# Layer-3 self-attention: scores of a 32-row group's four heads without query blocks, the mask as a bf16 product, three banks of scores

## The chip, the cores and the metric

The kernel runs on one core of one Trainium2 chip. The metric is the device time of one execution in microseconds (us), taken as the median of several runs. The core has five engines with queues of their own: TensorE (PE in the profile, with its weight loads in a row of their own, PEld), VectorE (DVE), ScalarE (ACT), GpSimd (POOL) and SyncE (SP, which issues transfers). Only PE computes products, and it writes them to PSUM, whose eight banks hold 512 fp32 columns each. DVE and ACT read PSUM; POOL does not take part in that here.

## The reference

The whole program is a stack of four layers, each with a cross-attention, a self-attention and a feed-forward part, on a state `x` of 2 batches x 128 tokens x 256 channels. The change lies in the self-attention of layer 3 alone. It is causal attention with 16 heads of 16 channels:

```python
    def _L3_attn_ref(x, Wq, Wk, Wv, Wo):
        ...
        scale = 1.0 / np.sqrt(DK).astype(np.float32)
        ...
        Q = split_heads(x @ Wq.T)
        K = split_heads(x @ Wk.T)
        V = split_heads(x @ Wv.T)
        S = jnp.einsum('bhqd,bhkd->bhqk', Q, K) * scale
        causal = jnp.tril(jnp.ones((t, t), dtype=bool))
        S = jnp.where(causal, S, NEG)
        P = jax.nn.softmax(S, axis=-1)
        O = jnp.einsum('bhqk,bhkd->bhqd', P, V)
        out = O.transpose(0, 2, 1, 3).reshape(b, t, D) @ Wo.T
        return out
    ...
    x = x + _L3_attn_ref(_layernorm(x, axis=-1), L3_attn_Wq, L3_attn_Wk, L3_attn_Wv, L3_attn_Wo)
```

Here `DK` is 16, so the scale is 0.25, and `NEG` is -1e30.

## The kernel before

The program runs layer part after layer part; each part is a function that writes out the order of every engine's instructions by hand, with semaphores between them. A part begins on every engine when the part before has added its result to `x`. The layer-3 self-attention is `layer_L3A`.

Its head is the layer norm: DVE takes mean and variance, POOL the inverse root (L221), DVE writes `xn` (L249), PE turns it (L279, four transposes into `bank_xT`), ACT copies it to `xT`. PE then makes the queries and keys in channel-major form (L324, each one bank: `bank_turn0` and `bank_turn1`) and the values in token-major form (L334, `bank_v`). fp32 products count as two PE instructions each, transposes as one.

The attention itself is `SmallAttention`. A unit is one batch and four consecutive heads; there are eight units, in the order of the batches. A head has only 16 of the 128 rows of `qT` and `kT`, so the products of scores take all 128 rows and a query block, in which the rows of the other heads are zero: `query_blocks` (L1508) multiplies `qT` by a 0/1 selector into eight blocks for each chunk of channels, batch 0 on DVE and batch 1 on POOL. For each unit

- PE makes four products of 128 x 128 into one of two banks of scores (L1524),
- DVE scales them and adds the mask into `self_exp` (L1582), takes the row maxima (L1586) and negates them (L1587),
- ACT takes the exponential with the negated maximum as bias, head by head (L1569),
- PE turns the four results into one of two banks (L1533), ACT copies them to `self_probsT` (L1564),
- PE reads: four products with `self_v_ones`, 17 columns wide, whose last column gives the denominator (L1543).

PE's order is written by hand: scores of unit m + 2, turn of unit m, read of unit m - 1. After the last unit of a batch DVE divides by the denominators (`finish`, L1594 and L1595). The tail turns `y` (L279), runs three idle products (L269), and makes the output product (L301), which DVE adds to `x` (L317).

Of the kernel before, what the change touches and what calls it, by code (L numbers as in the profile page):

```python
# [15 lines left out]
ALU = mybir.AluOpType  # L16
# [7 lines left out]
P = 128  # L24
# [52 lines left out]
def constants():  # L77
# [22 lines left out]
        "cos_tok": np.concatenate([cy, cy], 1), "sin_tok": np.concatenate([-sy, sy], 1),  # L100
        "eight": np.broadcast_to(np.arange(8, dtype=np.float32), (P, 8)),
# [1381 lines left out]


class SmallAttention:


    G = 4

    def __init__(self, L, width, bank_s, bank_t, bank_o, mask):  # L1490
        self.L, self.w, self.HT, self.NH = L, width, P // width, D // width
        self.bank_s, self.bank_t, self.bank_o, self.mask = bank_s, bank_t, bank_o, mask
        self.per = self.NH // self.G
        self.units = B * self.per
        self.qT, self.kT = L.sb("self_qT", [P, KC, T]), L.sb("self_kT", [P, KC, T])
        self.qd = L.sb("self_q_blocks", [P, B, KC, self.HT, P])
        self.vo = L.sb("self_v_ones", [P, B, self.NH, width + 1])
        self.e, self.pT = L.sb("self_exp", [P, 3, self.G, P]), L.sb("self_probsT", [P, 2, self.G * P])
        self.mx, self.inv = L.sb("self_minus_max", [P, 3, self.G]), L.sb("self_inv_den", [P, self.NH])
        self.s_qd, self.s_qd1, self.s_s, self.s_free, self.s_d, self.s_e, self.s_t, self.s_pT, self.s_o = (L.sem(n) for n in (  # L1500
            "q_blocks_ready", "q_blocks_of_1_ready", "self_scores_done", "self_scores_taken", "self_max_ready", "self_exp_ready",
            "self_turned", "self_probsT_ready", "self_read_step"))

    def query_blocks(self, eng, b, c, s_done):

        ht = self.HT
        sel = self.L.env.const("head16")
        eng.tensor_tensor(self.qd[:, b, c, :, :], self.qT[:, c, b * P:(b + 1) * P].unsqueeze(1).to_broadcast([P, ht, P]),  # L1508
                          sel.unsqueeze(2).to_broadcast([P, ht, P]), ALU.mult).then_inc(s_done, 1)

    def tensor(self, pe, s_vc):
        nc, G = self.L.nc, self.G

        def scores(m):
            b, g = divmod(m, self.per)
            if b == 0 and g % 2 == 0:
                pe.wait_ge(self.s_qd, g // 2 + 1)
            if b and g == 0:
                pe.wait_ge(self.s_qd1, KC)
            if m >= 2:  # L1520
                pe.wait_ge(self.s_free, m - 1)
            for h in range(G):
                c, j = divmod(g * G + h, self.HT)
                i = nc.tensor.matmul(self.bank_s[m % 2][:, h * P:(h + 1) * P], self.qd[:, b, c, j, :],  # L1524
                                     self.kT[:, c, b * P:(b + 1) * P], start=True, stop=True)
            i.then_inc(self.s_s, 1)

        def turn_exp(m):
            pe.wait_ge(self.s_e, m + 1)
            if m >= 2:  # L1530
                pe.wait_ge(self.s_pT, m - 1)
            for h in range(G):
                i = nc.tensor.transpose(self.bank_t[m % 2][:, h * P:(h + 1) * P], self.e[:, m % 3, h, :], self.L.env.const("ident"))  # L1533
            i.then_inc(self.s_t, 1)

        def read(m):
            b, g = divmod(m, self.per)
            if m == 0:
                pe.wait_ge(s_vc, 1)
            pe.wait_ge(self.s_pT, m + 1)  # L1540
            for h in range(G):
                at = (g * G + h) * (self.w + 1)
                i = nc.tensor.matmul(self.bank_o[b][:, at:at + self.w + 1], self.pT[:, m % 2, h * P:(h + 1) * P],  # L1543
                                     self.vo[:, b, g * G + h, :], start=True, stop=True)
            i.then_inc(self.s_o, 1)

        for m in range(2):
            scores(m)
        for m in range(self.units):
            if m + 2 < self.units:  # L1550
                scores(m + 2)
            turn_exp(m)
            if m:
                read(m - 1)
        read(self.units - 1)

    def scalar(self, act):
        nc = self.L.nc

        def copy(m):  # L1560
            act.wait_ge(self.s_t, m + 1)
            if m >= 2:
                act.wait_ge(self.s_o, m - 1)
            nc.scalar.activation(self.pT[:, m % 2, :], self.bank_t[m % 2][:, :], ACT.Copy).then_inc(self.s_pT, 1)  # L1564

        for m in range(self.units):
            act.wait_ge(self.s_d, m + 1)
            for h in range(self.G):
                i = nc.scalar.activation(self.e[:, m % 3, h, :], self.e[:, m % 3, h, :], ACT.Exp, bias=self.mx[:, m % 3, h:h + 1])  # L1569
            i.then_inc(self.s_e, 1)  # L1570
            if m:
                copy(m - 1)
        copy(self.units - 1)

    def vector(self, dve, chain, m):
        nc, G = self.L.nc, self.G
        b = m // self.per
        dve.wait_ge(self.s_s, m + 1)
        if m >= 3:
            dve.wait_ge(self.s_t, m - 2)  # L1580
        s = self.e[:, m % 3, :, :]
        nc.vector.scalar_tensor_tensor(out=s, in0=self.bank_s[m % 2][:, :].rearrange("p (h k) -> p h k", h=G),  # L1582
                                       scalar=self.w ** -0.5, in1=self.mask(b).unsqueeze(1).to_broadcast([P, G, P]),
                                       op0=ALU.mult, op1=ALU.add).then_inc(self.s_free, 1)
        dve.wait_ge(self.s_free, m + 1)
        chain(nc.vector.tensor_reduce(self.mx[:, m % 3, :], s, AX, ALU.max))  # L1586
        nc.vector.tensor_scalar(self.mx[:, m % 3, :], self.mx[:, m % 3, :], -1.0, None, ALU.mult).then_inc(self.s_d, 1)  # L1587

    def finish(self, dve, chain, b, y):

        nc = self.L.nc
        dve.wait_ge(self.s_o, (b + 1) * self.per)
        o = self.bank_o[b][:, 0:self.NH * (self.w + 1)].rearrange("p (h e) -> p h e", h=self.NH)
        chain(nc.vector.reciprocal(self.inv[:, :], o[:, :, self.w]))  # L1594
        return nc.vector.tensor_tensor(y[:, b, :].rearrange("p (h e) -> p h e", h=self.NH), o[:, :, 0:self.w],  # L1595
                                       self.inv[:, :].unsqueeze(2).to_broadcast([P, self.NH, self.w]), ALU.mult)
# [1586 lines left out]
def layer_L3A(env):  # L3183
# [34 lines left out]
    def _(pool):  # L3218
# [4 lines left out]
        for c in range(KC):  # L3223
            at.query_blocks(nc.gpsimd, 1, c, at.s_qd1)
# [665 lines left out]
```

## Time and profile before

| | |
|---|---|
| median of 3 runs | 1160.6 us (1160.6, 1168.58, 1158.97) |
| profiled execution, its own time | 1164.53 us |
| its span, first to last instruction | 1163.0 us |
| mean granted TensorE clock | 0.965 of full speed |
| PE busy | 1056.2 us, 91% of the span |
| layer-3 self-attention (from `x` ready to `x` ready) | 1001.7 to 1042.9 us of the span |

The profiled execution's own time is 1.5 us longer than its span, and 3.9 us over the median of the runs. All places below are in us from the start of its span. The granted clock of TensorE has two levels here, shown as 1.00 (2.4 GHz) and 0.50 (1.2 GHz); a value between them is a mean over a stretch with both.

### The profile page before, as it was taken

Reading aid. Unit: us, or ns where it says so; the run is one execution under the profiler, and the core shown is the slowest. Engines: PE = TensorE matmul, PEld = TensorE weight load, DVE = VectorE, ACT = ScalarE, POOL = GpSimd, SP = SyncE. Lnnn points to the kernel's source line nnn. Section 1 sums busy time; section 2 is a strip of 40 time slices with the busy share of each in tenths; the row PEclk is TensorE's granted clock in tenths of the full one; section 3 lists DMA queues with packets and bytes.
Section 4 is the critical chain, followed back from the end, with each engine's and each line's share of the span. In section 5 each row is a group of like instructions: output and inputs, shape, how many; then the busy total and the mean of one; then the engine's idle time right before and its main releaser. Section 6 shows DMA issues by size and latency. Waiting matters only on the chain.

```text
span 1163.0 us, 23033 instructions
## 1 busy us (share of the span) xinstructions
PE 1056.2 (91%) x9397; PEld 738.1 (63%) x9397; DVE 683.4 (59%) x1524; ACT 488.4 (42%) x1097; POOL 176.6 (15%) x176
## 2 busy tenths in 40 slices
PE   7989899998998899999999998888999961888998
PEld 6866566655886455555555665776666641776786
DVE  4544467664336867665666652646669978545333
ACT  2112156674323245555555675543445430142332
POOL 0003400000000000000000000003777774200000
PEclk9999989999999989999999999999999995987999
DMA  9311300002203100000000001103556553004661
GB/s 350 124 57 52 141 2 2 2 3 91 95 1 121 52 2 1 2 2 1 2 2 1 2 2 39 51 4 105 148 147 186 144 143 95 16 32 195 227 227 55
DMA packets 17015, 85.04 MB, mean 73 GB/s; under 512 B 3216, under 2 KB 4240, under 8 KB 13200
## 3 DMA queue, kind: packets, MB, share of 16 engines
q1 hardware_dynamic: 8720, 58.41, 13.2%
q0 software_dynamic: 8192, 25.17, 7.6%
q8 instruction: 75, 1.23, 0.4%
q14 instruction: 28, 0.23, 0.1%
HBM read 83.31 MB, written 0.26 MB: 72 GB/s over the span
## 4 chain that ended last, share of the span: by engine, by line
PE 69%; DVE 11%; POOL 10%; issue 5%; ACT 3%; DMA 1%; POOLq 0%; SPq 0%; DVEq 0%; ACTq 0%
POOL L2F_rows L2529 8%; PE L2X_bank_ring L1822 8%; PE L2X_bank_ring L1838 7%; PE L2X_bank_read L1852 6%; PE L1X_banks_scores L940 3%; PE L2X_bank_ring L3734 3%; PE L3F_bank_y L3406 3%; PE L1X_bank_proj L3684 2%; PE L1A_bank_qk L1191 2%; PE L0X_bank_moments L474 2%; PE L3F_bank_gate_up L3366 2%; PE L0X_bank_k L463 2%; PE L1X_bank_read L956 2%; PE L2X_bank_ring L3749 2%; DVE x L2765 2%
## 5 line engine op out<-in xcount | busy, mean ns | idle before, releaser
L2094 DVE TENSOR_REDUCE L2X_max_parts<-L2X_bank_ring 128x1 f32<-128x512 f32 x256 | 158.2, 683 | 83.9 <-PE L2X_bank_ring L1822 83.8
L2005 ACT ACTIVATE L2X_context_exp<-L2X_bank_ring 128x384 f32<-128x384 f32 (+1 forms) x384 | 144.0, 462 | 70.0 <-PE L2X_bank_ring L1838 67.3
L2529 POOL DMA_INDIRECT L2F_rows<-in_L2F_embed_dram,L2F_expert x128 | 133.8, 1045 | 56.2 <-issue 38.0
L1040 ACT ACTIVATE L1X_probs<-L1X_clipped,L1X_drop,L1X_keep 128x1024 f32<-128x1024 f32 x64 | 78.5, 1239 | 40.8 <-DVE L1X_clipped L1091 28.5
L1091 DVE TENSOR_SCALAR L1X_clipped<-L1X_banks_scores 128x1024 f32<-128x1024 f32 x64 | 75.4, 1220 | 32.6 <-PE L1X_banks_scores L940 29.7
L1852 PEld LDWEIGHTS L2X_bank_read<-L2X_context_exp,L2X_context_v_ones 128*32 128x32 f32 x2048 | 50.3, 109 | 44.4 <-issue 34.1
L1852 PE MATMUL L2X_bank_read<-L2X_context_exp,L2X_context_v_ones 128*32 128x128 f32 x2048 | 76.0, 278 | 1.1 <-ACT L2X_context_exp L2005 0.8
L2765 DVE SCALAR_TENSOR_TENSOR x<-L2F_rows,L2F_expert_weight,x 128x256 f32<-128x256 f32 x128 | 62.5, 488 | 4.6
L221 POOL TENSOR_TENSOR L2A_ln_var_inv_sqrt<-L2A_ln_var_plus_eps,consts 128x2 f32<-128x2 f32 x1 | 0.7, 697 | 349.3 <-DVE L2A_ln_var_plus_eps L216 349.3
L2632 ACT ACTIVATE L3X_k_features<-L2F_banks_pair 128x1024 f32<-128x1024 f32 x32 | 32.8, 1024 | 41.9 <-PE L2F_banks_pair L2400 41.9
L1822 PE MATMUL L2X_bank_ring<-L1X_kT,L2X_q_masked 32*128 32x512 f32 x224 | 47.1, 661 | 1.1 <-DVE L2X_q_masked L2121 1.1
L940 PE MATMUL L1X_banks_scores<-L1X_q_blocks,L1X_kT 32*128 32x256 f32 x512 | 37.6, 408 | 7.6 <-issue 3.4
L1838 PE MATMUL L2X_bank_ring<-L2X_q_and_max,L1X_kT 32*128 32x256 f32 (+1 forms) x384 | 41.5, 473 | 0.0
L956 PE MATMUL L1X_bank_read<-L1X_probs,L1X_v_ones 128*32 128x128 f32 x1024 | 39.8, 278 | 1.4 <-ACT L1X_probs L1040 1.4
L3542 DVE SCALAR_TENSOR_TENSOR L3F_silu<-L3F_tanh,L3F_bank_gate_up 128x192 f32<-128x192 f32 x17 | 6.0, 354 | 57.9 <-ACT L3F_tanh L3466 57.9
L956 PEld LDWEIGHTS L1X_bank_read<-L1X_probs,L1X_v_ones 128*32 128x32 f32 x1024 | 24.5, 109 | 24.2 <-issue 21.6
L463 PE MATMUL L0X_bank_k<-slot,ctxT 128*128 128x256 f32 x128 | 32.2, 397 | 6.0 <-DMA ctxT<-in_ctxT_dram 6.0
L269 PE MATMUL L2F_bank_sim<-consts 128*128 128x128 f32 x52 | 9.4, 358 | 30.9 <-DVE L2F_z L2752 30.9
L2400 PE MATMUL L2F_banks_pair<-slot,L3X_kT 64*128 64x256 f32 x256 | 36.3, 402 | 0.8 <-ACT L3X_kT L2591 0.8
L2750 DVE TENSOR_TENSOR L2F_rows<-L2F_rows,L2F_h 128x1024 f32<-128x1024 f32 (+1 forms) x17 | 19.8, 1162 | 28.3 <-DMA L2F_rows<-in_L2F_embed_dram,L2F_expert 28.1
L2413 PE MATMUL L2F_bank_sim<-slot,ctxT 128*128 128x256 f32 x128 | 36.2, 405 | 0.0
L2424 PEld LDWEIGHTS L2F_bank_sim<-L3X_k_features,L3X_v_ones 128*34 128x34 f32 x512 | 25.8, 111 | 15.8 <-issue 15.8
(668 smaller groups left out, 2162.4 us busy)
## 6 DMA issues: line engine op xcount, KB each, us to landing
L3F_expert_weights<-in_L3F_experts_dram SPq DMA_DIRECT2D x16, 1280.0 KB, 5.7
L0X_tokens<-in_L0X_tokens_dram SPq DMA_DIRECT2D x8, 512.0 KB, 15.1
ctxT<-in_ctxT_dram SPq DMA_DIRECT2D x7, 512.0 KB, 13.8
slot<-in_L1A_dram SPq DMA_DIRECT2D x1, 3584.0 KB, 11.6
slot<-in_L0F_dram SPq DMA_DIRECT2D x1, 3072.0 KB, 11.3
slot<-in_L1A_groups_dram SPq DMA_DIRECT2D x2, 1536.0 KB, 8.0
slot<-in_L2A_dram SPq DMA_DIRECT2D x1, 3072.0 KB, 11.8
slot<-in_L2F_dram SPq DMA_DIRECT2D x1, 2476.5 KB, 8.9
```

What stands on the lines that cost most here:

```text
L463: m = nc.tensor.matmul(bank_k[i % 3][:, u * D:(u + 1) * D], env.ctx(k, b, 2 * t + u), wk[:, k, :], start=(k == 0), stop=(k == KC - 1))
L940: i = nc.tensor.matmul(pair_s[(2 * n + r // 2) % NPAIR][:, at:at + 2 * P], kT[b][lo:lo + 32, c, t * P:(t + 1) * P], rhs, start=True, stop= ...
L956: i = nc.tensor.matmul(bank_o[32 * j:32 * j + 32, col:col + P], vop[:, t, h * VW:h * VW + 32], pr[:, u % NP, at:at + P], start=(t == 0 and ...
L1040: nc.scalar.activation(pr[:, u % NP, :], sc[:, u % NP, :], ACT.Exp, bias=drop[:, n:n + 1], scale=keep[:, n:n + 1]).then_inc(s_p, 1)
L1091: nc.vector.tensor_scalar(sc[:, u % NP, :], pair_s[u % NPAIR][:, :], CLIP, -CLIP, ALU.min, ALU.max).then_inc(s_cl, 1)
L1822: nc.tensor.matmul(bank[:, :], qm[32 * g:32 * g + 32, b, c, j, :], cT[s % SETS][32 * g:32 * g + 32, blk * 512:(blk + 1) * 512], start=True ...
L1838: nc.tensor.matmul(bank[:, 0:width(s)], cT[s % SETS][32 * g:32 * g + 32, t * P:(t + 1) * P], qx[32 * g:32 * g + 32, s % 2, 0:width(s)], st ...
L1852: i = nc.tensor.matmul(bank_o[32 * g:32 * g + 32, j * P:(j + 1) * P], cvp[:, t, h * VW:h * VW + 32], ex[:, n % NE, g, j * P:(j + 1) * P], ...
L2005: nc.scalar.activation(ex[:, n % NE, g, 0:width(s)], bank_of(s_e, done(n) + g + 1)[:, 0:width(s)], ACT.Exp, scale=SCALE).then_inc(s_e, 1)
L2094: nc.vector.tensor_reduce(parts[:, j, g, blk:blk + 1], bank_of(s_ft, n)[:, :], AX, ALU.max).then_inc(s_ft, 1)
L2529: pool.indirect_dma_start(out=rows[:, r, k, :], out_offset=None, in_=env.dram["L2F_embed"], in_offset=bass.IndirectOffsetOnAxis(idx[:, b, ...
L2765: i = nc.vector.scalar_tensor_tensor(out=env.x[:, b, :], in0=rows[:, r, k, P:EMB], scalar=wt[:, m % 3, k:k + 1], in1=env.x[:, b, :], op0=A ...
```

## The change

`SmallAttention` goes, and `layer_L3A` holds everything. Names that are new: `qz` (`q_of_twin`) are the queries, scaled by 0.25, in two copies: heads come in twins of 16 rows within each group of 32 rows, and copy `u` has zeros in the rows of the other twin. A constant `quarter_of_twin`, two columns, makes it. A unit is now one batch and one of the four 32-row groups, with the four heads that lie there (two chunks of channels, two twins). A product of scores contracts 32 rows, not 128. Before the four products of a unit, one bf16 product of the identity with the mask, broadcast over the four heads, fills the bank (512 columns), and the scores are accumulated onto it. POOL makes the two bf16 operands. There are three banks of scores, the third being `bank_x`. The queries go through `bank_o`, the keys through `bank_t`, one chunk in each bank. DVE takes the maxima from PSUM, negated in the same instruction; ACT takes the exponential from PSUM; the copy of the turned probabilities moves from ACT to DVE, the copy of the values from DVE to ACT. PE's order becomes: three masked scores first, then turn of unit n, masked scores of unit n + 3, read of unit n - 1. The reads are the same instructions as before.

```diff
+    bank_s = [L.bank(f"scores{j}") for j in range(2)] + [bank_x]
+    bank_t, bank_o = ([L.bank(f"{n}{j}") for j in range(2)] for n in ("turn", "read"))
+    bank_q, bank_k = bank_o, bank_t
...
-    at = SmallAttention(L, 16, bank_s, bank_t, bank_o, lambda b: env.const("causal"))
+    units = [(b, r) for b in range(B) for r in range(P // RG)]
...
+    def heads(r):
+
+        return [(8 * c + 2 * r + u, c, u) for c in range(KC) for u in range(2)]
...
+        def masked_scores(n):
+            b, r = units[n]
+            bank, lo = bank_s[n % NS], RG * r
+            if n >= NS:
+                pe.wait_ge(s_e, n - NS + 1)
+            nc.tensor.matmul(bank[:, :].rearrange("p (h k) -> p h k", h=G), ident16[:, :],
+                             causal16[:, :].unsqueeze(1).to_broadcast([P, G, P]), start=True, stop=False, skip_group_check=True)
+            for j, (h, c, u) in enumerate(heads(r)):
+                i = nc.tensor.matmul(bank[:, j * P:(j + 1) * P], qz[lo:lo + RG, u, c, b * P:(b + 1) * P],
+                                     kT[lo:lo + RG, c, b * P:(b + 1) * P], start=False, stop=True, skip_group_check=True)
+            i.then_inc(s_s, 1)
...
-        pe.wait_ge(s_kc, 1)
-        at.tensor(pe, s_vc)
+        pe.wait_ge(s_mask, 2)
+        pe.wait_ge(s_q0, 2)
+        pe.wait_ge(s_q1, 2)
+        pe.wait_ge(s_kc, KC)
+        for n in range(NS):
+            masked_scores(n)
+        pe.wait_ge(s_vc, 1)
+        for n in range(NU):
+            turn_exp(n)
+            if n + NS < NU:
+                masked_scores(n + NS)
+            if n:
+                read(n - 1)
+        read(NU - 1)
...
+        nc.gpsimd.tensor_copy(ident16[:, :], env.const("ident")).then_inc(s_mask, 1)
+        nc.gpsimd.tensor_copy(causal16[:, :], env.const("causal")).then_inc(s_mask, 1)
         L.clear_previous(pool)
-        pool.wait_ge(s_qc, 1)
-        for c in range(KC):
-            at.query_blocks(nc.gpsimd, 1, c, at.s_qd1)
...
-        nc.scalar.activation(at.kT[:, :, :].rearrange("p c t -> p (c t)"), bank_t[1][:, :], ACT.Copy).then_inc(s_kc, 1)
-        at.scalar(act)
+        act.wait_ge(s_q, 2)
+        for u in range(2):
+            nc.scalar.activation(qz[:, u, 1, :], bank_q[1][:, 0:T], ACT.Copy, scale=twin[:, u:u + 1]).then_inc(s_q1, 1)
+        act.wait_ge(s_k, 2)
+        nc.scalar.activation(kT[:, 1, :], bank_k[1][:, 0:T], ACT.Copy).then_inc(s_kc, 1)
+        act.wait_ge(s_v, 1)
+        nc.scalar.activation(vo[:, :, :, 0:HW], bank_v[:, :].rearrange("p (b h e) -> p b h e", b=B, h=NH), ACT.Copy).then_inc(s_vc, 1)
+        for n in range(NU):
...
+                i = nc.scalar.activation(e[:, n % 3, j, :], bank_s[n % NS][:, j * P:(j + 1) * P], ACT.Exp, bias=nmx[:, n % 3, j:j + 1])
...
+        for u in range(2):
+            nc.vector.tensor_scalar(qz[:, u, 0, :], bank_q[0][:, 0:T], twin[:, u:u + 1], None, ALU.mult).then_inc(s_q0, 1)
...
+            nc.vector.tensor_reduce(nmx[:, n % 3, :], bank_s[n % NS][:, :].rearrange("p (h k) -> p h k", h=G), AX, ALU.max,
+                                    negate=True).then_inc(s_m, 1)
...
+        for n in range(NS):
+            maxima(n)
+        for n in range(NU):
+            copy(n)
+            if n + NS < NU:
+                maxima(n + NS)
+            if n == NU // B + 1:
+                divide(0)
```

On PE, from the product of the values to the first two reads, the rows before are these; `x4` counts products, `turn` is the bank of the turned exponentials.

```order
L334 MATMUL L3A_bank_v<-slot0,L3A_xT 128x256 x4
L1524 MATMUL L3A_bank_scores0<-L3A_self_kT,L3A_self_q_blocks 128x128 x4
L1524 MATMUL L3A_bank_scores1<-L3A_self_kT,L3A_self_q_blocks 128x128 x4
L1524 MATMUL L3A_bank_scores0<-L3A_self_kT,L3A_self_q_blocks 128x128 x4
L1533 MATMUL L3A_bank_turn0<-consts,L3A_self_exp 128x128 x4
L1524 MATMUL L3A_bank_scores1<-L3A_self_kT,L3A_self_q_blocks 128x128 x4
L1533 MATMUL L3A_bank_turn1<-consts,L3A_self_exp 128x128 x4
L1543 MATMUL L3A_bank_read0<-L3A_self_v_ones,L3A_self_probsT 128x17 x4
L1524 MATMUL L3A_bank_scores0<-L3A_self_kT,L3A_self_q_blocks 128x128 x4
```

On PE, the same place in the changed kernel:

```order
L335 MATMUL L3A_bank_v<-slot0,L3A_xT 128x256 x4
L3114 MATMUL L3A_bank_scores0<-L3A_causal_bf16,L3A_ident_bf16 128x512
L3117 MATMUL L3A_bank_scores0<-L3A_kT,L3A_q_of_twin 128x128 x4
L3114 MATMUL L3A_bank_scores1<-L3A_causal_bf16,L3A_ident_bf16 128x512
L3117 MATMUL L3A_bank_scores1<-L3A_kT,L3A_q_of_twin 128x128 x4
L3114 MATMUL L3A_bank_xT<-L3A_causal_bf16,L3A_ident_bf16 128x512
L3117 MATMUL L3A_bank_xT<-L3A_kT,L3A_q_of_twin 128x128 x4
L3133 MATMUL L3A_bank_turn0<-consts,L3A_exp 128x128 x4
L3114 MATMUL L3A_bank_scores0<-L3A_causal_bf16,L3A_ident_bf16 128x512
L3117 MATMUL L3A_bank_scores0<-L3A_kT,L3A_q_of_twin 128x128 x4
L3133 MATMUL L3A_bank_turn1<-consts,L3A_exp 128x128 x4
```

Every group of scores has a mask product ahead of it, and three groups stand ahead of the first turn in both kernels; the scores now follow a turn instead of a read.

On PE, the end of the attention before, from the last scores on:

```order
L1524 MATMUL L3A_bank_scores1<-L3A_self_kT,L3A_self_q_blocks 128x128 x4
L1533 MATMUL L3A_bank_turn1<-consts,L3A_self_exp 128x128 x4
L1543 MATMUL L3A_bank_read1<-L3A_self_v_ones,L3A_self_probsT 128x17 x4
L1533 MATMUL L3A_bank_turn0<-consts,L3A_self_exp 128x128 x4
L1543 MATMUL L3A_bank_read1<-L3A_self_v_ones,L3A_self_probsT 128x17 x4
L1533 MATMUL L3A_bank_turn1<-consts,L3A_self_exp 128x128 x4
L1543 MATMUL L3A_bank_read1<-L3A_self_v_ones,L3A_self_probsT 128x17 x8
```

On PE, the end of the attention in the changed kernel, likewise from the last scores on:

```order
L3117 MATMUL L3A_bank_scores1<-L3A_kT,L3A_q_of_twin 128x128 x4
L3140 MATMUL L3A_bank_read0<-L3A_v_ones,L3A_probsT 128x17 x4
L3133 MATMUL L3A_bank_turn1<-consts,L3A_exp 128x128 x4
L3140 MATMUL L3A_bank_read1<-L3A_v_ones,L3A_probsT 128x17 x4
L3133 MATMUL L3A_bank_turn0<-consts,L3A_exp 128x128 x4
L3140 MATMUL L3A_bank_read1<-L3A_v_ones,L3A_probsT 128x17 x4
L3133 MATMUL L3A_bank_turn1<-consts,L3A_exp 128x128 x4
L3140 MATMUL L3A_bank_read1<-L3A_v_ones,L3A_probsT 128x17 x8
```

The stretch behind the last scores is the same three turns and the reads, with one group of reads more.

## Rows read from the trace of the kernel before

**Rows 1.** The page: the chain that ended last, by engine.

```profile
PE 69%; DVE 11%; POOL 10%; issue 5%; ACT 3%; DMA 1%; POOLq 0%; SPq 0%; DVEq 0%; ACTq 0%
```

**Rows 2.** The chain of waits, layer-3 self-attention: start us, us, what.

```profile
1010.40 4.06 DVE L3A_self_q_blocks L1508 x2
...
1016.62 1.29 ACT L3A_self_exp L1569 x4
...
1021.08 0.99 PE L3A_bank_scores L1524 x8
1022.07 0.44 PE L3A_bank_turn L1533 x4
1022.51 0.80 PE L3A_bank_read L1543 x8
...
1033.70 3.29 PE L3A_bank_read L1543 x16
...
1037.79 1.11 PE L3A_bank_xT L279 x4
1038.90 1.28 PE L3A_bank_v L269 x6
```

**Rows 3.** The timeline of PE: start us, us, [idle before <-releaser].

```profile
1004.77 0.66 PE L279 MATMUL L3A_bank_xT<-consts,L3A_xn 128*128 128x128 f32 x4 [1.11 <-DVE L3A_xn L249]
...
1013.08 1.95 PE L1524 MATMUL L3A_bank_scores<-L3A_self_kT,L3A_self_q_blocks 128*128 128x128 f32 x16
1015.81 1.13 PE L1524 MATMUL L3A_bank_scores<-L3A_self_kT,L3A_self_q_blocks 128*128 128x128 f32 x8 [0.78 <-DVE L3A_self_exp L1582]
1017.95 0.66 PE L1533 MATMUL L3A_bank_turn<-consts,L3A_self_exp 128*128 128x128 f32 x4 [1.01 <-ACT L3A_self_exp L1569]
...
1027.60 1.14 PE L1524 MATMUL L3A_bank_scores<-L3A_self_kT,L3A_self_q_blocks 128*128 128x128 f32 x8
...
1031.39 0.66 PE L1533 MATMUL L3A_bank_turn<-consts,L3A_self_exp 128*128 128x128 f32 x4 [1.42 <-ACT L3A_self_exp L1569]
```

**Rows 4.** Busy time in stretches: PE, PEld, DVE, ACT, POOL, granted clock, DMA.

```profile
1030.00:1032.00 2.00, 0.61 (x5) 0.55 (x6) 1.49 (x4) 1.94 (x6) 0.00 (x0) 1.00 0.00 0
1032.00:1034.00 2.00, 1.90 (x16) 1.74 (x16) 0.00 (x0) 1.74 (x6) 0.00 (x0) 0.93 0.01 4
1034.00:1036.00 2.00, 2.00 (x11) 2.00 (x11) 0.00 (x0) 0.33 (x1) 0.00 (x0) 0.50 0.00 0
```

**Rows 5.** Groups of instructions, 1003.5 to 1040.5: xcount | busy us, mean ns | idle before.

```profile
L1569 ACT ACTIVATE L3A_self_exp<-L3A_self_exp,L3A_self_minus_max 128x128 f32<-128x128 f32 x32 | 10.2, 391 | 8.1 <-DVE L3A_self_minus_max L1587 8.1
...
L1586 DVE TENSOR_REDUCE L3A_self_minus_max<-L3A_self_exp 128x4 f32<-128x512 f32 x8 | 5.5, 686 | 0.3
...
L1564 ACT ACTIVATE L3A_self_probsT<-L3A_bank_turn 128x512 f32<-128x512 f32 x8 | 4.6, 580 | 0.3 <-PE L3A_bank_turn L1533 0.3
```

**Rows 6.** The chain of waits in layer-2 cross-attention: products on one or four 32-row groups.

```profile
448.84 0.44 PE L2X_bank_ring L1784 x4
...
454.13 1.07 PE L2X_bank_ring L1822 x8
455.20 1.91 PE L2X_bank_ring L3734 x4
457.12 0.64 PE L2X_bank_ring L1838 x8
...
470.28 0.86 PE L2X_bank_ring L1838 x8
```

**Rows 7.** One line, L1784: weight loads, ns min/median/max; rows*columns, moving shape.

```profile
L1784 PEld LDWEIGHTS L2X_bank_ring<-L2X_self_kT,L2X_q_masked x128: 181/187/328, 408.7 to 707.5; 32*128 32x128 f32 x128
```

**Rows 8.** The chain of waits in layer 3's experts: bf16 products (192 columns), then fp32.

```profile
1075.06 1.10 PE L3F_bank_gathered L3355 x12
1076.15 1.85 PE L3F_bank_y L3406 x8
```

**Rows 9.** Groups on POOL: the nearest operation to its new copies.

```profile
L802 POOL TENSOR_TENSOR L0F_w_b<-L0F_w_a 128x256 f32<-128x256 f32 x4 | 2.9, 737 | 0.0
```

More of the change, by code:

```diff
@@ L1482, in layer_L1F @@
     L.close()
[L1485 to L1596, printed above, removed]
@@ L3186, in layer_L3A @@
     wq, wk, wv = (w(n).rearrange("p (k n) -> p k n", k=KC) for n in ("Wq", "Wk", "Wv"))
+    NH, HW, G, RG = 16, 16, 4, 32
     bank_x, bank_v = L.bank("xT"), L.bank("v")
-    bank_s, bank_t, bank_o = ([L.bank(f"{n}{j}") for j in range(2)] for n in ("scores", "turn", "read"))
+    bank_s = [L.bank(f"scores{j}") for j in range(2)] + [bank_x]
+    bank_t, bank_o = ([L.bank(f"{n}{j}") for j in range(2)] for n in ("turn", "read"))
+    bank_q, bank_k = bank_o, bank_t
     head = Head(L, bank_x)
@@ L3206, in _, with project_chunks, turn_exp, read @@
         L.begin(pe)
+        def masked_scores(n):
[9 more added lines that the diff above has]
+            i.then_inc(s_s, 1)
+        def project_chunks(banks, wt, s_done):
+            for c in range(KC):
+                for k in range(KC):
+                    i = nc.tensor.matmul(banks[c][:, 0:T], wt[:, k, c * P:(c + 1) * P], head.xT[:, k, :],
+                                         start=(k == 0), stop=(k == KC - 1))
+                i.then_inc(s_done, 1)
+        def turn_exp(n):
+            pe.wait_ge(s_e, n + 1)
+            if n >= 2:
+                pe.wait_ge(s_pT, n - 1)
+            for j in range(G):
+                i = nc.tensor.transpose(bank_t[n % 2][:, j * P:(j + 1) * P], e[:, n % 3, j, :], env.const("ident"))
+            i.then_inc(s_t, 1)
+        def read(n):
+            b, r = units[n]
+            pe.wait_ge(s_pT, n + 1)
+            for j, (h, c, u) in enumerate(heads(r)):
+                i = nc.tensor.matmul(bank_o[b][:, h * (HW + 1):(h + 1) * (HW + 1)], pT[:, n % 2, j * P:(j + 1) * P], vo[:, b, h, :],
+                                     start=True, stop=True)
+            i.then_inc(s_o, 1)
         env.wait_weights(pe, "L3A")
@@ L3238, in _, with maxima, copy, divide @@
         chain = Chain(dve, s_chain)
[L3239 removed]
+        nc.vector.memset(vo[:, :, :, HW:HW + 1], 1.0)
         head.vector(dve, chain)
         dve.wait_ge(s_q, 1)
[L3242 to L3252 removed]
+        for u in range(2):
+            nc.vector.tensor_scalar(qz[:, u, 0, :], bank_q[0][:, 0:T], twin[:, u:u + 1], None, ALU.mult).then_inc(s_q0, 1)
+        dve.wait_ge(s_k, 1)
+        nc.vector.tensor_copy(kT[:, 0, :], bank_k[0][:, 0:T]).then_inc(s_kc, 1)
+        def maxima(n):
+            dve.wait_ge(s_s, n + 1)
+            if n >= 3:
+                dve.wait_ge(s_e, n - 2)
+            nc.vector.tensor_reduce(nmx[:, n % 3, :], bank_s[n % NS][:, :].rearrange("p (h k) -> p h k", h=G), AX, ALU.max,
+                                    negate=True).then_inc(s_m, 1)
+        def copy(n):
+            dve.wait_ge(s_t, n + 1)
+            if n >= 2:
+                dve.wait_ge(s_o, n - 1)
+            nc.vector.tensor_copy(pT[:, n % 2, :], bank_t[n % 2][:, :]).then_inc(s_pT, 1)
+        def divide(b):
+            dve.wait_ge(s_o, (b + 1) * NU // B)
+            o = bank_o[b][:, 0:NH * (HW + 1)].rearrange("p (h e) -> p h e", h=NH)
+            chain(nc.vector.reciprocal(inv[:, :], o[:, :, HW]))
+            nc.vector.tensor_tensor(y[:, b, :].rearrange("p (h e) -> p h e", h=NH), o[:, :, 0:HW],
+                                    inv[:, :].unsqueeze(2).to_broadcast([P, NH, HW]), ALU.mult).then_inc(tail.s_y, 1)
+        for n in range(NS):
[6 more added lines that the diff above has]
+                divide(0)
+        divide(1)
         tail.vector(dve, chain)
```

35 lines of the change are left out of this document (18 added, 17 removed).

## The prediction

> **What bounds the kernel now.** I read the chain that ended last first, by engine: PE carries 69% of it [rows 1]. Then the same chain inside the layer-3 self-attention, in order of time [rows 2]. Its start is not PE: DVE spends 4.06 us on the query blocks of batch 0, and the first exponentials run at 1016.62 only. From 1018 to 1027.8 the chain is PE alone: scores 0.99, turn 0.44, read 0.80, together 2.23 us for a unit. The timeline of PE [rows 3] shows what the DVE work costs PE: it starts the first scores at 1013.08, as soon as its projections are done, then waits 0.78 and 1.01 us, and starts the first turn at 1017.95. It waits once more, 1.42 us before the turn at 1031.39. The stretches with the granted clock [rows 4] show a third cost: up to 1032 the clock is 1.00, from 1032 to 1034 it is 0.93 in the mean, so it fell at about 1033.7 (x at 1.00 and 2 - x at 0.50 give 0.93 for x = 1.72), and from 1034 to 1036 it is 0.50, which is 1.2 GHz. So PE's rows there cost double: 16 read instructions take 3.29 us [rows 2], where 8 took 0.80 in the middle of the loop.
>
> So this part has three prices: PE's work, 2.2 us a unit; some 3.2 us of waits of PE; and a slow clock from 1033.7 on.
>
> **The change, part by part.** The sum runs over PE, from 1013.08 on.
>
> Up to there nothing moves. The projections are the same products in the same order, now one chunk to a bank. POOL's two copies to bf16 hold 128 elements a row; the nearest row is an operation of 256 elements in 0.74 us [rows 9], so both are done within 1.5 us of the inverse root, and PE asks for them some 8 us later, behind its projections. If that cover were gone they would cost those 1.5 us once. The copies of queries and keys (four on DVE and ACT, each half as wide as the one of 0.58 us in [rows 5]) lie beside the key and value projections in the same way; the last one starts when the keys are done, and PE then has the values to make, eight instructions of 256 columns, 1.7 us by the slope of [rows 6] below.
>
> The products of scores keep their number: eight instructions a unit. That 32 rows in place of 128 make them neither shorter nor longer is read from layer 2, where `self_scores` (L1784) does the same thing, fp32 products of 32 rows and 128 columns, several heads in one row group: four instructions take 0.44 us on the chain [rows 6], 0.11 each. The middle of the loop here has 0.99 for eight, with the change from reads in it; I take 8 x 0.11 = 0.89.
>
> What the trace prices besides is the passage between full products and products of 32 rows. In layer 2 [rows 6] the group of L1838, which comes behind products of another height, takes 0.64 us with 256 columns and 0.86 with 384. So 128 columns are worth 0.22, and 0.64 less two of these leaves 0.20 that do not depend on the width. The way back costs as much: L3734, four products of 512 columns behind L1822's 32 rows, takes 1.91, and four times 0.43 (1.07 less 0.20 for L1822's two passes of 512) is 1.72. So a passage costs 0.20 us in either direction, and the change makes two for each unit, 16 in all. No unit made one before.
>
> The mask product is bf16 with 512 columns. Twelve bf16 products of 192 columns take 1.10 [rows 8], at most 0.092 each, 0.083 if 0.1 of it is the entry; 512 columns are then 0.22 to 0.245. I take 0.22. What a bf16 product does to the fp32 work behind it is not seen apart from the passage: L3406 behind the bf16 group has 1.85 for eight products of 256 columns, 1.72 by the slope above, so 0.12 more. I take it as covered by the passage, since both are a wait for the array; the upper bound is 0.12 for each of eight units on top, and as much on the way from a turn to a mask, 1.9 us in all. Nothing excludes that the whole entry is a little less, so below I allow 0.3.
>
> *Start.* Three masked units are 3 x (0.22 + 0.20 + 0.89 + 0.20) = 4.53 us, so PE could turn at 1017.61. Are the first exponentials there? Unit 0 is done at about 1014.55; the maximum is a reduction of 512 columns, 0.69, and four exponentials take 1.29 [rows 2, 5]: 1016.6. Yes, with 1 us to spare. So the early start on DVE is worth 0.34 us (1017.95 to 1017.61), since PE's own list has grown to fill the gap.
>
> *Loop.* From the first turn PE has eight turns and reads, 8 x (0.44 + 0.89) = 10.64, and five masked units, 5 x 1.51 = 7.55. Together 18.19: PE would be free at 1035.80, and the last read, whose results take some 0.15 to land, done at 1035.95. A unit with masked scores costs 2.84 us where it cost 2.23. Beside that DVE has a reduction and a copy a unit, 0.69 and 0.58 to 0.69, and ACT 1.29, so neither comes near PE. PE does not wait in this loop; in particular the 1.42 us are gone, because the third bank puts the scores three units ahead of their turn.
>
> *End.* At full clock the old loop had ended about 1.5 us earlier than it did: sixteen reads cost 3.29 where two groups of eight cost 1.6 to 1.8. Does the clock fall again? What PE did before it fell, from the last scores (1027.60) on, was turns, reads of 17 columns and one wait. What it did after it fell, from 1034 to 1036, was reads alone, busy 2.00 of 2.00 us, and the clock stayed at 0.50 [rows 4]. So being busy with reads does not raise it, and the new order has the same stretch behind its last scores, three turns and five groups of reads, 5.8 us from about 1030.0 on. I take the same fall at 1033.7. Then 2.1 us of work are left, mostly the last sixteen reads, and take 3.29/1.78 as long, 3.85 us: the last read is done at 1037.7, where it was done at 1036.99. The tail follows at the same clock as before.
>
> The sum: 0.7 us later, on a profiled execution of 1164.5. Behind this part comes the expert layer, whose work shifts as a whole. Against the median of the runs shown, 1160.6, that is 1161.3, and I predict 1161. As a balance: PE's waits of 0.78, 1.01 and 1.42 go, with the array running empty and filling again around each, some 4 us; 8 x 0.22 = 1.8 of masks and 16 x 0.20 = 3.2 of passages come.
>
> **Rivals.**
>
> *The clock stays up.* For it: the old stretch held an idle wait of 1.42 us, the new one has none, and the fall may come a little later than PE's last read. Against it: the stretch from 1034 to 1036, full of reads without a rise. Price: the reads end at 1035.95 in place of 1036.99, 1.04; the four transposes of the tail take 0.66 as at 1004.77 [rows 3], not 1.11, 0.45; its six idle instructions half of 1.28 [rows 2], 0.6; and the output product some 0.1. Together 2.2 faster: 1158.4.
>
> *The weight loads come into the open.* All four products of a unit sit in the same row group. If a load could not run while a product of its group runs, each of the 64 instructions would take its load on top. A load has 0.187 us in the profile [rows 7], of which half is latency that a queue overlaps, so at least 0.11 each, 7.1 us in all, and slower than before: 1168.4. It decides from the first 0.01 us that a load sticks out, since PE waits for nothing else. Against it: the four instructions in 0.44 of [rows 6] hold their loads of the same group already.
>
> This is also a rule of the Trainium skill ("TensorE: Matmul & The Clock Gate", Part 3, The mechanism: weight loads overlap running products only when the row group differs). By that rule the result would be the 1168.4; L1784's row disagrees with it, and I go by the row.
>
> *The entries add up.* Mask, passage and bf16 each with an entry of its own, up to 1.9 us by the bounds above, and what of it falls behind 1033.7 costs nearly double: about 3 us over my sum, 1164. For it: no row shows the three together. The clock could also fall earlier in the new stretch, which starts some 1.4 us later than the old one but has less idle; 2 us earlier would cost 1.7.
>
> **How the numbers follow.** The forecast (the same within a microsecond or two) gets 0.6, the clock 0.17, the entries 0.15, the loads 0.05, anything else 0.03. The likeliest is 1161. The range reaches from the clock's 1158.4 to the entries' 1164; single runs shown of one kernel lie from 1159.0 to 1168.6, so a median of a few has some 1.5 us of its own on either side: 1157 to 1166. About 1%, 11.6 us, is what a measurement of this kernel can tell from no change. The whole part is 41 us long, and no case above moves it by that much: faster 0.01, same 0.97, slower 0.02.
>
> **What would show it.** In the profile after: PE's first scores still at 1013, and its first turn at about 1017.6 without a wait for ACT; eight score instructions in 0.9 us, with 0.2 us between mask and scores and between scores and what follows; a unit of about 2.8 us in the middle of the loop; no wait of PE of over 0.3 us up to the last read; the clock at 0.50 from some point behind the last scores. It would be wrong if score instructions stand 0.2 us apart, if PE waits for DVE or ACT inside the loop, or if the clock holds through the last sixteen reads.

## The result and the profile after

Measured in turn with the kernel before, the changed kernel takes 1176.26 us (median of 10 executions, 1170.13 to 1180.25) against 1164.02 (10 executions, 1158.97 to 1168.58): a ratio of 1.0115, 95% interval 1.0089 to 1.0141. It is slower by a little over 1%. The forecast was 1161 with a range of 1157 to 1166, so it missed. It had started from 1160.6 for the kernel before, which took 1164.02 here: 3.4 us of the miss are that, and the change itself is worth 12.2, where 0.7 was forecast.

The 22 executions of the changed kernel on record, with those of the first experiment, fall into two groups, five at 1167.2 to 1170.1 us and 17 at 1173.9 to 1181.7; the profiled one read here, 1169.42, is of the first group, and the one read in the first experiment is of the second. The executions of one kernel also begin this part up to some 5 us apart, so I compare single executions inside the part: from the first of its four transposes of `xn` to the first product behind x. Before, that is from 1004.77 [rows 3] to 1043.02, 38.25 us. The timeline of PE has there, beside the end of the part, the projections of queries and keys (start us, us, what):

```profile
1006.11 5.41 PE L324 MATMUL L3A_bank_turn<-L3A_xT,slot 128*128 128x256 f32 x16 [0.69 <-ACT L3A_xT L261]
...
1043.02 1.80 PE L269 MATMUL L3F_bank_xT_and_hiddenT<-consts 128*128 128x128 f32 x14 [0.87 <-DVE x L317]
```

In the changed kernel it is from 1004.71 to 1049.08, 44.37 us.

The timeline of PE in the changed kernel, answering to [rows 3]:

```profile
1004.71 0.66 PE L280 MATMUL L3A_bank_xT<-consts,L3A_xn 128*128 128x128 f32 x4 [1.10 <-DVE L3A_xn L250]
...
1006.06 1.99 PE L3124 MATMUL L3A_bank_read<-L3A_xT,slot 128*128 128x256 f32 x8 [0.69 <-ACT L3A_xT L262]
1007.89 1.89 PE L3124 MATMUL L3A_bank_turn<-L3A_xT,slot 128*128 128x256 f32 x8
...
1011.34 0.38 PE L3114 MATMUL L3A_bank_scores<-L3A_causal_bf,L3A_ident_bf 128*128 128x512 bf16 x1
1011.65 1.15 PE L3117 MATMUL L3A_bank_scores<-L3A_kT,L3A_q_of_twin 32*128 32x128 f32 x8
...
1015.54 0.66 PE L3133 MATMUL L3A_bank_turn<-consts,L3A_exp 128*128 128x128 f32 x4
...
1017.92 0.38 PE L3114 MATMUL L3A_bank_scores<-L3A_causal_bf,L3A_ident_bf 128*128 128x512 bf16 x1
...
1020.70 0.38 PE L3114 MATMUL L3A_bank_xT<-L3A_causal_bf,L3A_ident_bf 128*128 128x512 bf16 x1
...
1023.79 1.76 PE L3117 MATMUL L3A_bank_scores<-L3A_kT,L3A_q_of_twin 32*128 32x128 f32 x8
1025.48 1.89 PE L3140 MATMUL L3A_bank_read<-L3A_v_ones,L3A_probsT 128*128 128x17 f32 x8
...
1028.66 2.07 PE L3117 MATMUL L3A_bank_scores<-L3A_kT,L3A_q_of_twin 32*128 32x128 f32 x8
...
1049.08 1.80 PE L270 MATMUL L3F_bank_xT_and_hiddenT<-consts 128*128 128x128 f32 x14 [0.87 <-DVE x L318]
```

No row from 1011.34 to the last read gives an idle time. In mid loop a unit takes 1020.70 - 1017.92 = 2.78 us. Then the same eight score instructions, 1.15 us until then, take 1.76 and 2.07, and the reads 1.89. The granted clock says why. The stretches of the changed kernel, cut where it falls (us, busy time of PE, granted clock, DMA share, GB/s), answering to [rows 4]:

```profile
1011.34:1024.17 12.83, 12.83 (x91) 1.00 0.01 1
1024.17:1042.42 18.25, 17.44 (x80) 0.50 0.00 0
```

PE is busy for 12.83 of 12.83 us, and behind that stretch the clock is at 1.2 GHz, while the seventh of the eight units gets its scores. Before, it fell at 1033.7, behind the last scores. The chain of waits shows a unit at either level (start us, us, what), answering to [rows 2]:

```profile
1018.09 0.22 PE L3A_bank_scores L3114
1018.30 1.08 PE L3A_bank_scores L3117 x8
1019.39 0.99 PE L3A_bank_read L3140 x8
1020.38 0.48 PE L3A_bank_turn L3133 x4
...
1028.30 0.43 PE L3A_bank_scores L3114
1028.73 2.00 PE L3A_bank_scores L3117 x8
1030.73 1.82 PE L3A_bank_read L3140 x8
1032.55 0.93 PE L3A_bank_turn L3133 x4
```

The first four pieces add up to 2.77 us, the last four to 5.18. DVE and ACT are far from being the bound; in the groups of instructions that answer to [rows 5], the exponentials wait for the maxima and the maxima for PE (busy us, mean ns, idle before):

```profile
L3190 ACT ACTIVATE L3A_exp<-L3A_bank_scores,L3A_minus_max 128x128 f32<-128x128 f32 x24 | 6.8, 368 | 9.5 <-DVE L3A_minus_max L3210 9.5
...
L3210 DVE TENSOR_REDUCE L3A_minus_max<-L3A_bank_scores 128x4 f32<-128x512 f32 x6 | 4.1, 692 | 8.3 <-PE L3A_bank_scores L3117 8.3
```

So the theory to test is this: products that contract 32 rows, issued one behind the other in one row group, keep PE busy but do not hold its clock. Its rivals: the added work on PE itself (passages, masks), and the short breaks at each passage as what lets the clock fall.

### The profile page after: what moved, and what is told of

Read it like the earlier page. It is cut to its first block, busy times and chain, and to the rows that moved or that the text cites. A ratio compares the mean times of both kernels' runs of the same rounds, so it can differ in the third digit from the quotient of the medians.

```text
span 1167.6 us, 23039 instructions
## 1 busy us (share of the span) xinstructions
PE 1062.7 (91%) x9405; PEld 742.6 (64%) x9405; DVE 678.2 (58%) x1515; ACT 484.5 (41%) x1092; POOL 170.6 (15%) x176
## 4 chain that ended last, share of the span: by engine, by line
PE 70%; DVE 11%; POOL 9%; issue 5%; ACT 2%; DMA 2%; POOLq 0%; SPq 0%; DVEq 0%; ACTq 0%
PE L2X_bank_ring L1708 7%; POOL L2F_rows L2415 7%; PE L2X_bank_ring L1724 7%; PE L2X_bank_read L1738 6%; PE L1X_banks_scores L941 3%; PE L2X_bank_ring L3716 3%; PE L3F_bank_y L3388 3%; DVE x L2651 2%; PE L1A_bank_qk L1192 2%; PE L0X_bank_k L464 2%; PE L0X_bank_moments L475 2%; PE L1X_bank_proj L3666 2%; PE L3F_bank_gate_up L3348 2%; PE L1X_bank_read L957 2%; PE L2X_bank_ring L3731 2%
```

## The experiments

### The changed kernel again

> The changed kernel as it is, for a second profile of it. The clock theory (scores of 32 rows in one row group keep PE busy without keeping its clock up): the granted clock falls to 0.50 before the last scores are done, the unit of a masked score group, turn and read takes 5 us or so from there on, not 2.8, and the layer-3 self-attention lasts 47 to 55 us where it lasted 41. The work theory (the growth is PE's longer list of masks and passages, the clock falls behind the last scores as before): units of 2.8 us up to the last scores and about 42 to 44 us for the part; then the loss of 12 us in the medians would have to lie in another part of the program.

1176.26 us, 1167.22 to 1181.66; ratio 1.0095, 1.0068 to 1.0123. Its profiled execution took 1181.66, the longest of the ten. Stretches, from the first mask product on, columns as above:

```profile
1015.83:1019.19 3.36, 3.36 (x22) 1.00 0.00 0
1019.19:1055.00 35.81, 35.00 (x150) 0.50 0.00 0
```

The clock falls 3.4 us behind the first mask product, where it took 12.8 in the other execution, and the part takes 1009.20 to 1061.42, 52.22 us. So the executions of this kernel differ in where the clock falls, inside the masked loop in both.

### All rows in the scores

The changed kernel with scores that contract all 128 rows; no instruction is added or taken away (each score then sums over several heads, so the values differ).

```diff
-                i = nc.tensor.matmul(bank[:, j * P:(j + 1) * P], qz[lo:lo + RG, u, c, b * P:(b + 1) * P],
-                                     kT[lo:lo + RG, c, b * P:(b + 1) * P], start=False, stop=True, skip_group_check=True)
+                i = nc.tensor.matmul(bank[:, j * P:(j + 1) * P], qz[:, u, c, b * P:(b + 1) * P],
+                                     kT[:, c, b * P:(b + 1) * P], start=False, stop=True, skip_group_check=True)
```

> The changed kernel, but the products of scores contract all 128 rows and not the 32 of their group, so that they are full products again (the scores are then sums over several heads: this part of the computation is changed). Same number of instructions and columns, no passage between heights. The clock theory: the clock holds up to the last scores as in the kernel before, the part is 8 to 16 us shorter than in the changed kernel, 1159 to 1167 in all. The work theory: 16 passages of 0.2 us go, 3 us, about 1173.

1160.29 us; ratio 0.9967, 0.9943 to 0.9991. The stretches:

```profile
1011.39:1029.80 18.41, 18.41 (x162) 1.00 0.00 1
1029.80:1032.46 2.66, 1.85 (x10) 0.51 0.00 0
```

Two rows of the timeline of PE, from one mask product to the next:

```profile
1019.10 0.38 PE L3114 MATMUL L3A_bank_xT<-L3A_causal_bf,L3A_ident_bf 128*128 128x512 bf16 x1
...
1021.49 0.38 PE L3114 MATMUL L3A_bank_scores<-L3A_causal_bf,L3A_ident_bf 128*128 128x512 bf16 x1
```

The clock now holds through all eight masked units (the last scores begin at 1024.10 and take 1.05 us) and nearly to the last read. A unit takes 2.39 us, 0.39 less than with 32 rows: two passages of 0.195. The part takes 33.66 us (1004.76 to 1038.42). The 16 us between the medians of this kernel and the changed one are five times what the passages can be, 8 x 0.39 = 3.1 at most.

### The mask product twice

The changed kernel with each mask product issued twice (`for _ in range(2):` around it, the second overwriting the first): more work on PE, and more of it at full height.

> The changed kernel with each mask product made twice (the second starts the bank anew, so the result is the same): eight more full products of 512 columns on PE. The clock theory: the added full products hold the clock up longer, so that a kernel with more work is faster, 1162 to 1172. The work theory: 8 x 0.22 us more, about 1178.

1168.78 us; ratio 1.0038, 1.0011 to 1.0065. With 8 x 0.21 = 1.7 us more work it is 7.5 us faster than the changed kernel. The stretches:

```profile
1014.53:1032.50 17.97, 17.97 (x125) 1.00 0.00 1
1032.50:1044.33 11.83, 11.02 (x55) 0.50 0.00 0
```

The fall comes as the last scores end (1031.48 and 1.15 us). The price of the added work cannot explain a faster kernel; where the clock falls can.

### The kernel before with 32 rows in its scores

No mask product and no new order: the kernel before, whose score products contract only the unit's row group (the queries are taken without blocks, so each score is a sum over two heads).

```diff
-                i = nc.tensor.matmul(self.bank_s[m % 2][:, h * P:(h + 1) * P], self.qd[:, b, c, j, :],
-                                     self.kT[:, c, b * P:(b + 1) * P], start=True, stop=True)
+                i = nc.tensor.matmul(self.bank_s[m % 2][:, h * P:(h + 1) * P], self.qT[32 * g:32 * g + 32, c, b * P:(b + 1) * P],
+                                     self.kT[32 * g:32 * g + 32, c, b * P:(b + 1) * P], start=True, stop=True)
```

> The kernel before, but its products of scores contract 32 rows, those of one row group for each unit, with the queries in place of the query blocks (which are still made), so the scores are those of two heads added up: this part of the computation is changed. No mask product, two banks, everything else as before. The clock theory: the clock falls inside the loop of the old kernel too, and the median is 6 to 14 us over the kernel before, 1170 to 1178. The work theory: 16 passages of 0.2 us, of which the old waits of PE take up a part, 1.5 to 3 us, 1165 to 1167.

1174.94 us (6 executions); ratio 1.009, 1.0061 to 1.0119. The stretches:

```profile
1012.87:1016.40 3.53, 2.67 (x25) 1.00 0.00 0
1016.40:1048.95 32.55, 30.73 (x138) 0.50 0.00 1
```

The height of the scores alone makes the kernel before as slow as the changed one. PE has the first two of its old waits (0.86 and 1.00 us). In the kernel before the clock is 1.00 up to 1032 [rows 3, 4]; with 32 rows it falls at 1016.4 and stays at 0.50 through the whole loop.

### The heights exchanged

What if not the 32-row scores but the passages let the clock fall? Here the mask contracts 32 rows and the scores all 128, so there are as many passages. This run and the two that follow were taken on another chip, where the kernel before has a median of 1161.44; it was 1163.55 beside the four runs above. Between the two sets I compare ratios.

```diff
-            nc.tensor.matmul(bank[:, :].rearrange("p (h k) -> p h k", h=G), ident16[:, :],
-                             causal16[:, :].unsqueeze(1).to_broadcast([P, G, P]), start=True, stop=False, skip_group_check=True)
+            nc.tensor.matmul(bank[:, :].rearrange("p (h k) -> p h k", h=G), ident16[lo:lo + RG, :],
+                             causal16[lo:lo + RG, :].unsqueeze(1).to_broadcast([RG, G, P]), start=True, stop=False, skip_group_check=True)
...
-                i = nc.tensor.matmul(bank[:, j * P:(j + 1) * P], qz[lo:lo + RG, u, c, b * P:(b + 1) * P],
-                                     kT[lo:lo + RG, c, b * P:(b + 1) * P], start=False, stop=True, skip_group_check=True)
+                i = nc.tensor.matmul(bank[:, j * P:(j + 1) * P], qz[:, u, c, b * P:(b + 1) * P],
+                                     kT[:, c, b * P:(b + 1) * P], start=False, stop=True, skip_group_check=True)
```

> The heights are swapped: the mask product contracts the 32 rows of the unit's row group, and the four score products all 128 rows (the mask is added for 32 of the 128 queries only, and each score sums over all eight heads' rows, so the values differ). Each unit still has its two passages between heights, 16 in the loop. Theory of the 32-row scores (they keep TensorE busy and do not hold its clock): the clock stays at 1.00 up to the last scores; the time is that of the run with full rows, 1160.3, and 16 x 0.20 = 3.2 us of passages: 1163.5, 1161 to 1166. Theory of the passages (the short breaks in which the array changes height let the clock fall): it falls inside the masked loop as in the changed kernel, 1174 to 1177.

1161.02 us; ratio 0.9999, 0.9984 to 1.0014. The stretches, and the timeline from one mask product to the next:

```profile
1013.41:1034.30 20.89, 20.89 (x163) 1.00 0.00 1
1034.30:1036.56 2.26, 1.45 (x9) 0.51 0.00 0
```

```profile
1025.28 0.39 PE L3114 MATMUL L3A_bank_scores<-L3A_causal_bf,L3A_ident_bf 32*128 32x512 bf16 x1
1025.59 1.16 PE L3117 MATMUL L3A_bank_scores<-L3A_kT,L3A_q_of_twin 128*128 128x128 f32 x8
...
1027.97 0.39 PE L3114 MATMUL L3A_bank_scores<-L3A_causal_bf,L3A_ident_bf 32*128 32x512 bf16 x1
```

The clock holds up to 1034.30, behind the last scores (1028.28 and 1.16 us), with 16 passages in the loop: they are not what lets it fall. A unit takes 2.69 us, 0.30 more than without passages (2.39), so they cost 0.15 each here. The theory of the passages falls.

### 64 rows in the scores

As in the experiment with all rows, with `lo // 64 * 64` and 64 rows for the slices of `qz` and `kT`.

> The score products contract the 64 rows that hold the unit's row group instead of its 32 (a score then also sums over the other group's rows, so the values differ); all else is as in the changed kernel, the passages between heights too. Theory of the 32-row scores: the height of the products counts, so the time lies between the changed kernel's 1176.3 and the 1160.3 of full rows; if the clock falls behind the last scores, 1163 to 1166, if still inside the loop but later, 1167 to 1172. Theory of the passages: 1174 to 1177, as with 32 rows.

1165.30 us; ratio 1.0028, 1.001 to 1.0047. The stretches:

```profile
1012.25:1029.40 17.15, 17.15 (x125) 1.00 0.00 1
1029.40:1039.57 10.17, 9.36 (x47) 0.50 0.00 0
```

The clock falls behind the last scores (1027.48 and 1.16 us), 17.1 us behind the first mask product. Products and order are the same with 128, 64 and 32 rows, and the ratios lie in that order, 0.9967, 1.0028 and 1.0095, with intervals that do not overlap. Not all of the step from 128 to 64 rows is the clock: of its 0.6%, some 7 us, the passages, which 64 rows make as well, can be up to 3.1.

### Full rows, with a query block per head

The units of the changed kernel, with the height of the kernel before: a query block per head, zero outside its 16 rows (eight copies of a chunk, from the bank, on DVE and ACT), four consecutive heads to a unit, and waits so that a unit starts when its four blocks are there.

```diff
+        "quarter_of_head": np.where(i[:, None] // 16 == np.arange(8)[None, :], 0.25, 0.0).astype(np.float32),
...
-        return [(8 * c + 2 * r + u, c, u) for c in range(KC) for u in range(2)]
+        return [(4 * r + j, r // 2, 4 * (r % 2) + j) for j in range(4)]
...
+            if b == 0:
+                pe.wait_ge((s_q0, s_q1)[r // 2], 4 * (r % 2) + 4)
+                pe.wait_ge((s_kc, s_k1c)[r // 2], 1)
...
+                i = nc.tensor.matmul(bank[:, j * P:(j + 1) * P], qz[:, u, c, b * P:(b + 1) * P],
+                                     kT[:, c, b * P:(b + 1) * P], start=False, stop=True, skip_group_check=True)
...
+        for u in range(4):
+            nc.vector.tensor_scalar(qz[:, u, 0, :], bank_q[0][:, 0:T], of_head[:, u:u + 1], None, ALU.mult).then_inc(s_q0, 1)
         dve.wait_ge(s_k, 1)
         nc.vector.tensor_copy(kT[:, 0, :], bank_k[0][:, 0:T]).then_inc(s_kc, 1)
+        for u in range(4, 8):
+            nc.vector.tensor_scalar(qz[:, u, 0, :], bank_q[0][:, 0:T], of_head[:, u:u + 1], None, ALU.mult).then_inc(s_q0, 1)
```

> Masked units with full rows: the query blocks are one per head (eight copies of a chunk, seven of eight 16-row stripes zero, made by DVE and ACT from the banks), a unit is four consecutive heads, and each score contracts all 128 rows. Mask product, three banks and reads stay as in the changed kernel. Theory of the 32-row scores: the clock holds through the loop as in the run with full rows, 1160.3, and the further 12 copies of queries are hidden behind projections and earlier units: 1160, 1158 to 1163, a ratio of 0.995 to 0.999 against the kernel before. Theory of the work: 8 x 0.22 = 1.8 us of masks come and some 4 us of PE's waits go, 16 passages do not come, so 2 us faster than before as well; it differs in the place of the clock's fall, which it puts inside the loop. If instead the copies hold PE back, PE waits ahead of the third to fifth unit, up to 2 us each, and the time is 1163 to 1167.

1158.88 us (1155.69 to 1162.50, 12 executions); ratio 0.9973, 0.9959 to 0.9986: a little faster than the kernel before, and 1.4% faster than the change (0.9973 / 1.0115 = 0.986; 0.983 to 0.989 with both intervals taken together). The stretches, and two rows of the timeline of PE:

```profile
1012.18:1030.70 18.52, 18.52 (x162) 1.00 0.01 1
1030.70:1033.18 2.48, 1.67 (x9) 0.50 0.00 0
```

```profile
1012.39 1.05 PE L3120 MATMUL L3A_bank_scores<-L3A_kT,L3A_q_of_head 128*128 128x128 f32 x8
...
1024.89 1.05 PE L3120 MATMUL L3A_bank_scores<-L3A_kT,L3A_q_of_head 128*128 128x128 f32 x8
```

PE is busy throughout, so the copies hold nothing back. The part takes 33.65 us (1005.55 to 1039.20), 4.6 less than before, of which 1.7 is not the change's: the projections of that execution before ran partly at half clock, 5.41 us for 16 instructions where the two groups of eight of the changed kernel take 3.72, from 1006.06 to 1009.78. This kernel computes the right values, contracts 128 rows of which 112 of the queries are zero, and holds the clock for 18.5 us; with full rows, where 64 are zero, it was 18.4. So what tells in these runs is the rows that a product contracts, not how many of them carry values.

The kernels side by side, in order of the clock's fall, counted from the first product of the scores or masks:

| kernel | rows in a score | clock at 1.00 for, us | the part, us | ratio |
|---|---|---|---|---|
| changed, second execution | 32 | 3.4 | 52.22 | 1.0095 |
| before with 32 rows | 32 | 3.5 | 50.84 | 1.009 |
| changed | 32 | 12.8 | 44.37 | 1.0115 |
| 64 rows | 64 | 17.1 | 41.24 | 1.0028 |
| mask twice | 32 | 18.0 | 42.92 | 1.0038 |
| full rows | 128 | 18.4 | 33.66 | 0.9967 |
| full rows, a block per head | 128 | 18.5 | 33.65 | 0.9973 |
| before | 128 | 20.6 | 38.25 | 1 |
| heights exchanged | 128 | 20.9 | 37.71 | 0.9999 |

What decides is how much of the part is left when the clock falls: the scores of nearly two units and six of the eight groups of reads in the first execution of the changed kernel, 1.7 to 1.9 us of products in the two versions with full rows.

Each row is one execution, and the two of the changed kernel lie 9.4 us apart, so small steps in this order say little. In four of them (before, before with 32 rows, 64 rows, heights exchanged) the part also holds the 1.7 us of projections at half clock. All executions have their mean granted clock over the whole program on record. Its median is 0.955 for the changed kernel and for the kernel before with 32 rows; it is 0.963 with 64 rows and 0.964 with the mask twice, and 0.966 to 0.968 for the kernel before and the three versions with scores of 128 rows. As an estimate, 0.012 less over some 1170 us is 28 us more at half clock, or 14 us of PE's time; the medians differ by 12.2 and 12.7.

## Why the prediction was wrong

**What held.** The passage costs 0.20 us in the middle of the loop, as worked out from layer 2: 0.195 from the comparison with full rows. In the first three units, where one follows another directly, it is less: a unit takes 1.40 us there (1011.34 to 1012.74) and 1.10 with full rows (1011.39 to 1012.49), 0.15 for each passage. Score instructions of 32 rows in one row group are not longer: eight in 1.08 us with one passage, 0.88 without, against 0.89. The mask is 0.22, and a unit at full clock 2.78 us against 2.84. PE has no wait in the loop, and POOL's two copies take 0.28 and 0.40 us and are done at 1004.49. The first turn comes without a wait, 4.2 us behind the first mask product (predicted 4.53); that they stand 2.1 and 1.7 us earlier than forecast is mainly due to the projections, whose clock in this execution did not drop; so "Up to there nothing moves" held for the work and not for its clock, which differs from one execution to the next.

The two rivals of extra work fell. The weight loads did not come into the open: that would make 0.22 of each 0.11. The Trainium skill ("TensorE: Matmul & The Clock Gate", Part 3, The mechanism) lets a load overlap a running product only where the row groups differ; eight score instructions of one row group, with their eight loads, in 0.88 us do not agree with that.

**What failed.** The step under *End*: "I take the same fall at 1033.7", behind the last scores. Without any fall the sum ended at 1035.95, 22.9 us behind the start of the scores. Here the last read ended at 1041.63, 30.3 behind, though at full clock no piece of work was dearer than its term: the fall came 12.8 us behind the start instead of 20.6. In the second execution it came at 3.4, and the last read ended 38.4 us behind the start (1015.83 to 1054.19). The mentioned case, a fall 2 us earlier for 1.7 us, had the right direction and was far too small; so "no case above moves it by that much" was wrong as well, and with it a chance of 0.97 for no change.

The reasoning behind it stopped half way. I asked what PE did before the clock fell, and found turns, reads and a wait; I then carried the place of the fall over to a loop whose scores, which had held the clock so far, were no longer the same products. The trace of before held a warning, in the layer from which I took their durations. Four stretches of layer-2 cross-attention, and the timeline of PE in the second and third (L1822, L1784 and L1838 contract 32 rows, L1852 all 128):

```profile
405.70:409.10 3.40, 2.23 (x11) 1.35 (x12) 1.54 (x5) 0.00 (x0) 0.00 (x0) 0.50 0.02 5
409.10:412.50 3.40, 3.40 (x19) 2.62 (x14) 2.69 (x5) 0.98 (x4) 0.00 (x0) 0.50 0.00 0
412.50:415.90 3.40, 3.40 (x24) 1.88 (x26) 2.17 (x6) 1.97 (x6) 0.00 (x0) 0.50 0.00 0
446.00:450.00 4.00, 4.00 (x50) 2.70 (x46) 1.92 (x4) 2.40 (x9) 0.00 (x0) 1.00 0.02 4
```

```profile
407.71 2.09 PE L1822 MATMUL L2X_bank_ring<-L1X_kT,L2X_q_masked 32*128 32x512 f32 x8
409.58 0.84 PE L1784 MATMUL L2X_bank_ring<-L2X_self_kT,L2X_q_masked 32*128 32x128 f32 x3
...
410.43 3.05 PE L1838 MATMUL L2X_bank_ring<-L2X_q_and_max,L1X_kT 32*128 32x256 f32 x12
...
413.37 2.25 PE L1822 MATMUL L2X_bank_ring<-L1X_kT,L2X_q_masked 32*128 32x512 f32 x7
415.54 0.79 PE L1852 MATMUL L2X_bank_read<-L2X_context_exp,L2X_context_v_ones 128*32 128x128 f32 x16
```

From 407.7 to 415.5 PE is busy with products of 32 rows alone, and the clock stays at 0.50, just as it did for the reads in [rows 4], which I did use. It is a warning and no proof: behind that stretch the clock is at 1.00 again, and from 446 to 450, where such products alternate with products of 128 rows, it is 1.00 throughout. It is 1.00 in the rows from which I took the durations [rows 6] as well. In L1822 and L1838 several row groups work at once: eight products of 512 columns take 1.07 us in L1822, where four of full height take 1.91 in L3734. In the new loop all products of a unit stand in one row group. A duration and what it does to the clock are two prices, and I took over the first alone.

**What is shown and what is not.** Shown: the 32-row scores make the kernel slower by way of the clock (scores at 128 rows take the loss away, with and without passages; 32 rows bring it to the kernel before; more full-height work lessens it). The waits that the change removes can be worth what was forecast, though the place of the clock's fall differs as well: with full rows and a block per head the kernel is 0.27% faster (0.14 to 0.41), 1.6 to 4.8 of 1161 us, where 4 us of waits less 1.8 of masks are 2.2. Open: why the fall comes at 3.4 us in one execution of the changed kernel and at 12.8 in another; and whether products of 32 rows would hold the clock if they ran on all four row groups at once, as no run here spreads a unit's 32-row scores over them.

## What to carry to other kernels

When an edit changes the shape of products, look not only for what they last but for a stretch of the trace that holds products of that shape alone, in the same arrangement, and read the granted clock there. A product of fewer rows takes no less time, and here it cost 1% of the kernel by the clock; zero rows that keep the height, made by engines with time to spare, were cheaper than rows left out. And where PE is the bound, price the loop at both clock levels and let the range hold both.

## What the runs showed of the hardware

- The clock fell while PE was busy without a break: 12.83 of 12.83 us in the changed kernel, 3.36 of 3.36 in its second execution, each before a fall to 1.2 GHz. The Trainium skill ("TensorE: Matmul & The Clock Gate", Part 1, What's actually happening) lists half clock as the state of an idle or cold array; these rows do not agree, since PE ran at 0.50 with 17.44 us of 18.25 busy.
- More work made a kernel faster: a second mask product in each unit, 1.7 us in all, took 7.5 us off the median.
- With 32, 64 and 128 rows in the same score products the clock fell 12.8 (or 3.4), 17.1 and 18.4 us behind the first mask product of the profiled executions. In layer 2, where products of 32 rows alternate with products of 128, it was 1.00 (446 to 450, PE busy for 4.00 of 4.00 us).
- In the middle of the loop a passage between heights costs 0.195 us where the fp32 products are the low ones, and 0.15 where the bf16 product is.
